# Eight-layer transformer on one core: ternary weights, a layer norm and the split of two sequences made within the feature attention; order of the first loads and products; result stored by sequence

**Profile.** The page is one execution under the profiler, slowest core; times in us unless marked ns, Lnnn a source line. Parts: engine busy times, 40 slices in busy tenths (PEclk is TensorE's granted clock), DMA queues, the critical chain, the costliest instruction groups (busy, mean ns, idle before and its releaser), DMA issues. The chain is left out here.

```text
span 4615.2 us, 66833 instructions
## 1 busy us (share of the span) xinstructions
PE 4301.1 (93%) x23718; PEld 2388.0 (52%) x23752; DVE 3017.3 (65%) x7437; ACT 2512.8 (54%) x5643; POOL 804.6 (17%) x550
## 2 busy tenths in 40 slices
PE   6999999999999996778698999999999998999998
PEld 2333343433333332557444666666666665555555
DVE  5777777777777776957684776676766766334343
ACT  3666666656666665633364767767676775111111
POOL 2322444443322311522100000000000000000000
PEclk7999999999999998989798999999999999999999
DMA  7455345344345450010200101101101101000001
GB/s 147 74 74 85 66 65 83 53 67 62 68 70 84 69 72 19 1 37 14 92 1 31 32 26 31 36 26 31 32 25 36 31 26 71 0 0 0 0 0 37
DMA packets 182660, 204.66 MB, mean 44 GB/s; under 512 B 44491, under 2 KB 164939, under 8 KB 180694
## 3 DMA queue, kind: packets, MB, share of 16 engines
q1 hardware_dynamic: 182358, 200.72, 22.2%
HBM read 139.90 MB, written 60.78 MB: 43 GB/s over the span
## 5 line engine op out<-in xcount | busy, mean ns | idle before, releaser
L465 DVE TENSOR_REDUCE L0x_maxes<-L0x_ps_max 128x1 f32<-128x512 f32 x1536 | 989.6, 685 | 289.2 <-PE L0x_ps_max L730 286.9
L646 ACT ACTIVATE L0x_probs<-L0x_ps_sc 128x1024 f32<-128x1024 f32 x768 | 777.5, 1026 | 429.5 <-PE L0x_ps_sc L719 423.7
L730 PE MATMUL L0x_ps_max<-L0x_kstack,L0x_qstack 96*128 96x512 bf16 x1536 | 595.0, 388 | 27.6 <-DVE L0x_maxes L465 21.3
L2668 ACT ACTIVATE L3x_pexp<-L3x_ps,L3x_nmax 128x77 f32<-128x77 f32 (+2 forms) x1536 | 600.3, 432 | 0.0
L719 PE MATMUL L0x_ps_sc<-L0x_qstack,L0x_kstack 104*128 104x512 bf16 x1536 | 524.2, 382 | 10.9 <-ACT L0x_probs L646 6.4
L2550 DVE TENSOR_REDUCE L3x_nmax<-L3x_ps 128x2 f32<-128x154 f32 (+2 forms) x768 | 346.5, 507 | 242.2 <-PE L3x_ps L2781 239.8
L741 PE MATMUL L0x_ps_out<-L0x_probs,L0x_vpad 128*32 128x512 f32 x3072 | 413.1, 610 | 9.1 <-ACT L0x_heads_raw L654 8.6
L2676 ACT COPY L3x_pT<-L3x_ps 128x512 f32<-128x512 f32 x512 | 275.0, 593 | 226.7 <-PE L3x_ps L2789 226.3
L2189 ACT ACTIVATE L3f_act_g<-L3f_ps_gu 128x512 f32<-128x512 f32 x128 | 76.4, 597 | 564.6 <-PE L3f_ps_gu L2234 564.6
L730 PEld LDWEIGHTS L0x_ps_max<-L0x_kstack,L0x_qstack 96*128 96x128 bf16 x1536 | 149.1, 97 | 421.3 <-DVE L0x_maxes L465 322.9
L2566 DVE TENSOR_SCALAR L3x_pexp<-L3x_pexp,L3x_rsum 128x77 f32<-128x77 f32 (+2 forms) x1536 | 357.8, 306 | 6.8
(11 more groups left out here) (374 smaller groups left out, 6810.0 us busy)
## 6 DMA issues: line engine op xcount, KB each, us to landing
L0x_kstack<-parts_scratch SPq DMA_DIRECT2D x144, 256.0 KB, 9.2
L0x_qstack<-parts_scratch SPq DMA_DIRECT2D x144, 256.0 KB, 14.3
parts_scratch<-L0x_kparts SPq DMA_DIRECT2D x24, 768.0 KB, 3.6
parts_scratch<-L0x_qparts SPq DMA_DIRECT2D x24, 768.0 KB, 4.3
rel_scratch<-L3x_rel_e SPq DMA_DIRECT2D x32, 408.0 KB, 2.4
L3x_rel_d<-prob_scratch SPq DMA_DIRECT2D x32, 408.0 KB, 3.1
L0x_kv_in<-in_ctxT SPq DMA_DIRECT2D x16, 512.0 KB, 5.3
L3x_rel_t<-rel_scratch SPq DMA_DIRECT2D x32, 154.0 KB, 2.4
```

The costliest lines, as they stand in the source:

```text
L465: V.tensor_reduce(maxes[:, t, head:head + 1], ps_max[:, unit % 2, :], AX.X, ALU.max).then_inc(max_taken, 1)
L646: nc.scalar.activation(probs[:, n % 4], ps_sc[:, 2 * (n % 2):2 * (n % 2) + 2, :], ACT.Exp, scale=HD ** -0.5).then_inc(probs_ready, 1)
L730: nc.tensor.matmul(ps_max[:, unit % 2, :], qstack[q.parity][0:ROWS, head, t * P:(t + 1) * P], kstack[q.parity][0:ROWS, head, :], start=Tru ...
L2668: i = nc.scalar.activation(pexp[:, n % 4, e, a:b], ps[:, SB + 2 * (n % 2) + e, a:b], ACT.Exp, bias=nmax[:, n % 4, s, e:e + 1], accum_out=s ...
```

**Old kernel.**

| what | value |
|---|---|
| time, median of 3 (lowest, highest) | 4612.67 us (4611.46, 4613.87) |
| profiled execution: own time, span | 4616.98 us, 4615.2 us |
| TensorE busy | 4301.1 us (93%) |
| VectorE busy | 3017.3 us (65%) |
| ScalarE busy | 2512.8 us (54%) |
| GpSimd busy | 804.6 us (17%) |
| mean granted TensorE clock | 0.97 |
| TensorE busy, clock: 0 to 115 us | 70.88 us, 0.78 |
| TensorE busy, clock: 2050 to 2100 us (feature attention) | 43.03 us, 0.97 |
| TensorE busy, clock: 2200 to 2250 us (end of it, start of the ternary phase) | 24.75 us, 0.64 |
| TensorE busy, clock: 4560 to 4616 us (end) | 39.46 us, 0.88 |

**Computes.**

```python
def _L2_xattn_ref(x, y, Wq, bq, Wk, bk, Wv, bv, Wp, bp):      # feature attention
    q = jax.nn.softmax(_heads(x @ Wq.T + bq), axis=-1)
    k = jax.nn.softmax(_heads(y @ Wk.T + bk), axis=-1)
    v = _heads(y @ Wv.T + bv)
    k_cumsum = jnp.sum(k, axis=-2, keepdims=True)
    D_inv = 1.0 / jnp.sum(q * k_cumsum, axis=-1, keepdims=True)
    kv = jnp.einsum('bhnd,bhne->bhde', k, v)
    out = q + jnp.einsum('bhnd,bhde->bhne', q, kv) * D_inv
    out = out.transpose(0, 2, 1, 3).reshape(x.shape[0], x.shape[1], C)
    return out @ Wp.T + bp

def _L2_ffn_ref(x, W1, b1, W2, b2):                           # ternary feed-forward
    def _quantize(W):
        gamma = jnp.mean(jnp.abs(W))
        return jnp.clip(jnp.round(W / (gamma + EPS)), -1.0, 1.0)
    h = jax.nn.relu(jnp.einsum('bsd,fd->bsf', x, _quantize(W1)) + b1)
    return jnp.einsum('bsf,df->bsd', h, _quantize(W2)) + b2

x = x + _L0_xattn_ref(_layernorm(x, axis=-1), ctx_1024, ctx_1024, ...)   # softmax attention
x = x + _L0_ffn_ref(_layernorm(x, axis=-1), ...)                         # softmax self-attention with gates
x = x + _L1_xattn_ref(_layernorm(x, axis=-1), ctx_1024, ...)             # softmax attention
x = x + _L1_ffn_ref(_layernorm(x, axis=-1), ...)                         # block-quantised feed-forward
x = x + _L2_xattn_ref(_layernorm(x, axis=-1), ctx_1024, ...)
x = x + _L2_ffn_ref(_layernorm(x, axis=-1), ...)
x = x + _L3_xattn_ref(_layernorm(x, axis=-1), ctx_1024, ...)             # attention to three streams
x = x + _L3_ffn_ref(_layernorm(x, axis=-1), ...)                         # feed-forward of routed experts
```

**Modification.**

- Start: the sequences 2 to 7 and the weights of L0f are loaded after the first stacks and the second context, no longer before them; the first query stack is issued ahead of that context. The first sequence's keys are multiplied and split before its norm is turned and its queries are made. GpSimd fills `vpad` before the first deviation, and ScalarE runs one exponential at once.
- The weights of L2x, its first two contexts and the weights of L2f are loaded during L1f, into tiles that live on.
- L2x: GpSimd adds the bias to `x_res` before it makes the softmax of the queries, not after it. In the first two rounds VectorE takes the queries first. VectorE sums the magnitudes of L2f's weights at the start and does one of their six quantising passes in each of rounds 0 to 5; the norm, the turn and the split into three parts of L2f's sequences 0 and 1 are done in the rounds up to 7.
- L2f starts with its first product, and norms and splits only sequences 2 to 7.
- L3f: the loops over sequences are unrolled on GpSimd, VectorE, ScalarE and TensorE, TensorE's wait at each sequence's end falls away, and each sequence is stored when it is complete (the last one in four parts).

```diff
+FIRST = [(2, "k", 0), (3, "k", 1), (14, "xnT", 0), (18, "xnT", 1), (24, "q", 0), (26, "q", 1)]
+FIRST_K_AT = 4
...
             context(Item(0))
             load_weights("L0x", "cross")
-            for b in range(1, SEQS):
-                load_sequence(sp, T, G, b)
-            load_weights("L0f", "mixture")
+            load_sequence(sp, T, G, 1)
...
                     stacked(nxt, 0, k_part, kstack)
+                if q.number == -1:
+                    sp.wait_ge(q_out, nxt.count(16, 16))
+                    stacked(nxt, 1, q_part, qstack)
                 if ahead.there and ahead.cross and ahead.later:
                     if nxt.cross:
                         sp.wait_ge(taken["v"], nxt.count(2, 2))
                     context(ahead)
-                if nxt.there:
+                if q.number == -1:
+                    for b in range(2, SEQS):
+                        load_sequence(sp, T, G, b)
+                    load_weights("L0f", "mixture")
+                if q.number >= 0 and nxt.there:
                     sp.wait_ge(q_out, nxt.count(16, 16))
                     stacked(nxt, 1, q_part, qstack)
...
-            rstd_of(Item(0))
             nc.gpsimd.memset(vpad[0][:], 1.0).then_inc(vpad_ones, 1)
             nc.gpsimd.memset(vpad[1][:], 1.0).then_inc(vpad_ones, 1)
+            rstd_of(Item(0))
...
+            nc.scalar.activation(act_spot[:], G["one"][:], ACT.Exp).then_inc(act_warm, 1)
...
+            for key in FEATURE_LOADS:
+                sp.dma_start(G["feature"][key][:], T["L2x"][key]).then_inc(G["feature_in"], 16)
+            for seq in range(2):
+                sp.dma_start(G["feature"]["kv_in"][:, seq], T["ctxT"][seq]).then_inc(G["feature_in"], 16)
+            for key in TERNARY_LOADS:
+                sp.dma_start(G["ternary"][key][:], T["L2f"][key]).then_inc(G["ternary_in"], 16)
+            sp.wait_ge(G["feature_in"], 16 * len(FEATURE_LOADS) + 32)
+            sp.wait_ge(G["ternary_in"], 16 * len(TERNARY_LOADS))
...
                 if there(r):
+                    bias(r)
                     softmax_of_queries(r)
-                    bias(r)
-                if there(r + 3):
+                if normed(r + 3):
                     deviation(r + 3)
...
+            def magnitudes():
+                V.memset(ones[:], 1.0).then_inc(w_step, 1)
+                for k, w in enumerate((w1, w2)):
+                    V.tensor_reduce(rowsum[:, k:k + 1], w[:].rearrange("p a b -> p (a b)"), AX.X, ALU.add,
+                                    apply_absolute_value=True).then_inc(w_step, 1)
...
+            def ternary(i):
+
+                k, stage = i // 3, i % 3
+                w, wq_ = (w1, w1q) if k == 0 else (w2, w2q)
+                dve.wait_ge(w_step, 5 + i)
+                if stage == 0:
+                    V.tensor_scalar(w[:], w[:], rgamma[:, k:k + 1], MAGIC, ALU.mult, ALU.add).then_inc(w_step, 1)
+                elif stage == 1:
+                    V.tensor_scalar(w[:], w[:], -MAGIC, 1.0, ALU.add, ALU.min).then_inc(w_step, 1)
+                else:
+                    V.tensor_scalar(wq_[:], w[:], -1.0, None, ALU.max).then_inc(w_step, 1)
...
+            magnitudes()
             for r in range(-2, SEQS + 1):
                 if there(r - 1):
                     summed(r - 1)
+                if there(r + 1) and r < 0:
+                    take_queries(r + 1)
                 if there(r + 1):
                     key_totals(r + 1)
                 if there(r):
                     blocks_kept(r)
                 if there(r + 1):
                     scaled_values(r + 1)
+                if there(r + 1) and r >= 0:
                     take_queries(r + 1)
...
-                if there(r + 3):
+                if normed(r + 3):
                     moments(r + 3)
...
+                if 0 <= r < 6:
+                    ternary(r)
+                if r in (SEQS - 2, SEQS - 1):
+                    early_rest(r + 2)
+                    early_low(r + 2)
...
-            tokens_turned(0)
-            tokens_turned(1)
-            pe.wait_ge(w_step, 2)
-            nc.tensor.matmul(ps_t[:, 2, 0:1], ones[:], rowsum[:, 0:1], start=True, stop=True).then_inc(sum_ps, 1)
-            pe.wait_ge(w_quant, 1)
             for g in range(AHEAD):
                 hidden(g)
-            pe.wait_ge(w_step, 7)
-            nc.tensor.matmul(ps_t[:, 2, 1:2], ones[:], rowsum[:, 1:2], start=True, stop=True).then_inc(sum_ps, 1)
-            pe.wait_ge(w_quant, 2)
...
+            for seq in range(SEQS):
+                for first, n in ([(0, TILES)] if seq < SEQS - 1 else [(t, 1) for t in range(TILES)]):
+                    sp.wait_ge(y_taken, seq * E * TILES + (E - 1) * TILES + first + n)
+                    sp.dma_start(T["out"][seq].rearrange("(t p) d -> p t d", p=P)[:, first:first + n, :],
+                                 x_sb[:, seq * TILES + first:seq * TILES + first + n, :]).then_inc(stored, 16)
...
-                    if n >= 2:
+                    if n >= 2 or seq:
                         pe.wait_ge(y_taken, seq * E * TILES + n - 1)
...
-                pe.wait_ge(y_taken, seq * E * TILES + E * TILES)
```

More of the change, by code:

```diff
@@ L168, in softmax_attentions @@
         wait_spot = ph.sb("wait_spot", [P, 1], F32)
+        act_spot = ph.sb("act_spot", [P, 1], F32)
         mv = ph.sb("mv", [P, TILES, 2], F32)
@@ L249, in due @@
         def due(q, n):
+            if q.number == -2:
+                return [(Item(0), w, c) for m, w, c in FIRST if m == n]
             near = [q.plus(k) for k in (-1, 0, 1, 2)]
@@ L423, in statistics @@
                 if tiles[0] == 0 and q.layer == 0:
-                    dve.wait_ge(G["x_in"] if q.seq else G["x0_in"], 16 * (SEQS - 1) if q.seq else 16)
+                    if q.seq < 2:
+                        dve.wait_ge(G["x1_in"] if q.seq else G["x0_in"], 16)
+                    else:
+                        dve.wait_ge(G["x_in"], 16 * (SEQS - 2))
                 elif tiles[0] == 0:
@@ L614, in steps @@
                         query_lengths(ahead)
-                    if not ahead.later and n == k_at["cross"]:
+                    if not ahead.later and n == FIRST_K_AT:
                         first_split(taken["k"], kf, kparts, k_step, k_split)
@@ L884, in _ @@
                 dve.wait_ge(consts, 4)
+        near, nearer = ExitStack(), ExitStack()
         for f, name, kind in PHASES:
+            if f is quantised_ffn:
+                G["ternary"], G["ternary_in"] = ternary_weights(nc, near), st.enter_context(nc.semaphore("ternary_in"))
+                G["feature"], G["feature_in"] = feature_weights(nc, nearer), st.enter_context(nc.semaphore("feature_in"))
+            if f is ternary_ffn:
+                nearer.close()
+            if f is streams_attention:
+                near.close()
             if f is ternary_ffn:
@@ L890, in build @@
                 f(nc, T, G, name, kind)
[L891 to L895, removed]
 class Norm:
@@ L959 @@
 BIAS_ROWS = (0, 32, 64)
+FEATURE_LOADS = ("wkv", "wq", "bqk", "mask", "wo", "bv", "bo")
+TERNARY_LOADS = ("w1", "b1", "w2", "b2")
+EARLY = 2
 def quantised_ffn(nc, T, G, name, kind):
@@ L1313, in feature_attention @@
         xn = ph.sb("xn", [P, TILES, D], F32)
[L1314 to L1318, removed]
+        wkv, wq, bqk, mask, wo, bv, bo, kv_in = [G["feature"][k] for k in (*FEATURE_LOADS, "kv_in")]
+        w1, w2, w1q, w2q, xparts = [G["ternary"][k] for k in ("w1", "w2", "w1q", "w2q", "xparts")]
         bv_wide = ph.sb("bv_wide", [P, C, P], F32)
-        bo = ph.sb("bo", [P, D], F32)
-        mask = ph.sb("mask", [P, P + H8], F32)
-        kv_in = ph.sb("kv_in", [P, 2, C, S], F32)
+        ones = ph.sb("ones", [P, P], F32)
+        rowsum = ph.sb("rowsum", [P, 2], F32)
+        gamma = ph.sb("gamma", [P, 2], F32)
+        rgamma = ph.sb("rgamma", [P, 2], F32)
         xnT = ph.sb("xnT", [P, C, S], F32)
@@ L1338, in feature_attention @@
         ps = ph.ps("ps", [P, 8, 512], F32)
-        weights_in, context_in, constants, row_ps, row_ready = (
-            ph.sem("weights_in"), [ph.sem(f"context{b}_in") for b in range(2)], ph.sem("constants"), ph.sem("row_ps"), ph.sem("row_ready"))
+        context_in, constants, row_ps, row_ready = (
+            [ph.sem(f"context{b}_in") for b in range(2)], ph.sem("constants"), ph.sem("row_ps"), ph.sem("row_ready"))
+        w_step, x_high, x_mid, x_low = ph.sem("w_step"), ph.sem("x_high"), ph.sem("x_mid"), ph.sem("x_low")
         bn_done, stats_ready, pool_step, rstd_ready, xn_ready, biased = (
@@ L1356, in feature_attention @@
             for what, ahead, size in ROUND_UNITS:
-                if 0 <= r + ahead < SEQS:
+                if 0 <= r + ahead < SEQS + EARLY * (what == "xnT"):
                     mine = [(at + k) % 8 for k in range(size)]
@@ L1366, in there, with normed, rows @@
             return 0 <= seq < SEQS
+        def normed(seq):
+            return 0 <= seq < SEQS + EARLY
+        def rows(seq):
+            return (seq % SEQS) * TILES
```

(127 more changed lines are left out.)

43 lines of the change are left out of this document (11 added, 32 removed).

**Forecast.** TensorE was taken to set the pace over most of the span, with gains in its idle stretches: 4 + 16 + 4 + 5 - 6 + 20 + 12 + 6 = 61 us, so 4552 us, 8 times in 10 between 4536 and 4572.

**Outcome.** The edit saved 1.3% of the run time.

The changed kernel takes 4550.74 us (median of 4, 4548.55 to 4554.77) against 4613.24 us (median of 4); the ratio is 0.9866, 95% interval 0.9854 to 0.9879. The profiled executions have spans of 4615.2 and 4547.6 us, 5.1 us further apart than the medians.

| stretch, from mark to mark | before, us | after, us | difference |
|---|---|---|---|
| start to the first product of the scores | 66.60 | 73.71 | +7.1 |
| to the first transfer of L1f, end of the softmax attentions | 1740.79 | 1736.56 | -4.2 |
| to TensorE's first product of the feature attention | 193.96 | 191.60 | -2.4 |
| to the end of VectorE's last sum there | 227.53 | 208.02 | -19.5 |
| to the first product of the ternary phase | 18.43 | 1.57 | -16.9 |

What follows compares the result with a forecast made beforehand.

Steps and rivals of the forecast that it cites:

- the start: Start of the softmax attentions: query stack comes sooner once loads sharing its queues move later, despite context and key products; 4 us gained.
- the ternary phase: Boundary after the feature attention's last sum: only about 1 us remains, giving 17 us; second weight's stall gives about 3.
- the end: Kernel's end: a last store of one tile saves 12 us; dropping the waits at the sequences' ends counts 6 us.
- The bias add in GpSimd's idle time: Feature attention: VectorE's sum of the heads no longer slowed, 8 x 2.05 = 16 us.
- TensorE's clock: Feature attention: with the bias moved, TensorE keeps its clock, about 4 us more.
- Weights at hand and earlier queries: Opening rounds of the feature attention: weights ready and queries taken earlier give about 5 us, shown by no row.
- The price of the moved work: Feature attention: quantising passes and early splits lie mostly in VectorE's waits for TensorE; 6 us charged.

**Why the prediction was right, and where it was not.**

The kernel was forecast at 4552 us and took 4550.74 us. The main cause is what was named: TensorE stood idle around and within the feature attention and at the end, and those waits are gone or shorter. Of 67.6 us between the two profiled executions, 19.5 fell within the feature attention, 16.9 at the start of the ternary phase, and 21.8 from the start of the routed experts to the end. One step was wrong, the start: 4 us were to be gained there and 7.1 us were lost. That the total came out all the same is luck: the ternary phase gave 5.0 us more than forecast, the end 3.8 us more, and three stretches for which nothing was forecast gave 8.5 us.

- **The bias add in GpSimd's idle time (forecast 16 us, and 4 us by TensorE's clock).** Right. VectorE's sum of the heads, 3.27 us beside the bias add, takes 1.23 us without it, in all 8 rounds. With only the bias put back behind the softmax of the queries the attention took 18.6 us more and the kernel 4566.70 us. Of that, TensorE waits 13.1 us longer for the heads (28.0 against 14.9 us), where 16 had been counted, and its 982 matmuls of the attention, as many as in the changed kernel, are busy 186.2 us in place of 179.6 us, 6.5 us where 4 had been counted, at a mean granted clock of 0.90 against 0.93. In the turn of the heads the two levels show: five of its eight turns took 1.79 to 1.97 us in the kernel before and two in the changed kernel, the others 1.09 us. The idle time just before does not tell them apart: 2.54 us stand before a turn of 1.09 us in the kernel before, and before one of 1.97 us in the run with the bias put back.
- **Weights at hand and earlier queries (forecast 5 us).** Taking the queries first is worth 7.2 us: with their old place TensorE waits 5.5 us for them again. The weights at hand give little more, because the attention's first product then waits 7.3 us for the norm in place of 9.2 us for a load; this lies ahead of the 19.5 us, in a stretch that is 2.4 us shorter.
- **The price of the moved work (forecast 6 us).** The two gains make 25.8 us and the attention fell by 19.5 us, so quantising passes, norms and early splits cost about 6.3 us, if the two gains add; this was not run alone.
- **The ternary phase (forecast 17 us and 3 us).** Its first product follows the last sum by 1.57 us in place of 18.43 us, 16.9 us as forecast. From there to the streams' phase it is 8.1 us shorter, not 3: TensorE stands idle 5.2 us less, of which the stall for the second weight was 4.3 us, and is busy 2.9 us less (182.8 against 179.9 us); what shortened its work is not shown.
- **The end (forecast 12 us and 6 us).** The last sum is followed by 2.7 us in place of 15.1 us. The routed experts up to that sum are 9.5 us shorter; with TensorE's wait at each sequence's end put back 6.0 us return, and the other 3.5 us are left for the unrolled loops, which was not run alone.
- **The start (forecast 4 us gained).** Wrong: the first product of the scores starts 7.1 us later. The step that failed is that the query stack shared the queues with the loads that were moved, and would come sooner without them. The first key stack is issued 2.9 us earlier (32.35 against 35.29 us), but from there to the first product it takes 41.4 us in place of 31.3 us. The windows of the kernel before (us, busy time of each engine, granted clock, DMA share, GB/s) show the loads nearly gone between 25 and 30 us, before the stacks are issued at 35.3 us:

```profile
20.00:25.00 5.00, 3.84 (x7) 1.01 (x5) 0.00 (x0) 1.03 (x2) 0.00 (x0) 1.00 1.09 368
25.00:30.00 5.00, 3.83 (x8) 1.35 (x8) 3.84 (x4) 1.03 (x2) 0.00 (x0) 1.00 0.16 39
```

  With the context ahead of the query stack, the same loads put back early cost the stacks nothing: 34.8 us from that issue to the first product, against 35.5 us with them late. Two other things decided it. The second context, now issued behind both stacks, is there for its key products at 65.6 us in place of 56.4 us, and in TensorE's order its two key products stand ahead of the first product of the scores: with the context ahead of the query stack again the kernel took 4545.05 us, and the 41.4 us became 35.5 us. And a tile of one element for ScalarE's early exponential, allocated ahead of the stacks, moves them and the tiles around them by 32 bytes, and the same 200.72 MB then keep the DMA engines busy for 24.2% of the span in place of 22.2%: with this undone as well the kernel took 4541.33 us, and the first product started at 64.4 us, 2.2 us earlier than before the change and 32.2 us after the issue. The prediction had seen the context's place and priced it too low; the shift it had not seen. The new order of the first sequence's products, the earlier fill and the early exponential were not run alone.
- **The rest of the softmax attentions (nothing forecast).** By the end of the softmax attentions only 2.9 us of the lost 7.1 are left. Over eight sequences in the middle, from 850 to 1456 us of the kernel before, the changed one takes 599.3 us against 606.2 us; its granted clock in two windows from about 770 to 1200 us is 0.98 and 0.99, where it was 0.96 and 0.97 before. It loses 3.9 us again in the last sequence, where the clock is 0.74 in the window of the last products, against 1.00 before. Why the clock held in one place and fell in the other was not tried and stays open.

**What to carry to other kernels.**

When VectorE and GpSimd work at the same time, on the same tiles or, as here, on different ones, look at what one instruction takes in each place, not only at who waits: an add that takes 3.27 us in a row of 1.22 us adds was worth 16.0 us here, the largest gain that a run shows by itself, for the price of swapping two lines. Work for the next phase, put into an engine's waits, cost about 6 us here (not run alone) and saved 16.9 us at the boundary between the phases and more behind it. Before loads are moved off a queue, look whether they are still on it, and follow what then stands last in each engine's order; and put small new tiles behind the large ones that transfers write.

**What the runs showed of the hardware.**

- A shift of 32 bytes of the stacks and the tiles around them in SBUF (the first stack from byte 107264 to 107296 of each partition) raised the DMA engines' time for the same bytes by about 8.5%: 24.2% of the span against 22.3% with only the small tile moved to the end, in spans of 4547.6 and 4546.9 us. While the stacks were in flight the queue moved 117 GB/s with the shift and 126 GB/s without it (the windows below). The Trainium skill, "DMA: Bandwidth & Descriptors", section "How a descriptor splits into AXI transactions", says that a descriptor is read in transactions of 256 bytes that start at multiples of 256. 107264 is one and 107296 is not, so by an estimate from that rule a row of 1,024 bytes would be cut into five in place of four; the page does not say that it holds for the address that a transfer writes to. The trace agrees in direction; the transactions themselves no run shows, and no other shift was tried.
- The stacks fill the DMA engines at a third of the rate of plain loads. The changed kernel moves 117 GB/s at a DMA share of 1.14 while they run, and the kernel before 368 GB/s at 1.09 in its first loads, shown above. A stack's transfer has rows of 1,024 bytes in 16 partitions; what makes it slow was not tried. The changed kernel, then the same with the tile last:

```profile
45.00:50.00 5.00, 0.00 (x0) 0.00 (x0) 2.77 (x9) 5.00 (x11) 0.00 (x0) 0.50 1.14 117
```
```profile
45.00:50.00 5.00, 0.00 (x0) 0.00 (x0) 3.83 (x12) 5.00 (x11) 0.00 (x0) 0.50 1.13 126
```

- The blocking works both ways. A small operation of GpSimd that took 0.20 us in the kernel before takes 1.09 us when it starts beside one of VectorE's quantising passes in the changed kernel, and ends 0.06 us after that pass:

```profile
2141.37 1.19 DVE L1568 TENSOR_SCALAR ternary_w<-ternary_w 128x2048 f32<-128x2048 f32 x1
```
```profile
2141.53 1.09 POOL L1427 TENSOR_TENSOR L2x_negmean<-L2x_mv,L2x_negone 128x4 f32<-128x4 f32 x1 [7.92 <-DVE L2x_mv L1477]
```
